# Taking the constant products out of the norms and the quantised feed-forward of an eight-core transformer kernel

### Which function is being tuned?

```python
h = tok(x)                                   # embeddings, [256 tokens, 256]
h = h + L0_attn(layernorm(h))                # causal, 16 heads of 16, low-rank terms
h = h + L0_ffn(layernorm(h))                 # quantised, see below
h = h + L1_attn(layernorm(h) * g + b)        # wide attention, 16 heads of 64
h = h + L1_tower(layernorm(h))               # six layers: local attention + feed-forward

def fp4_linear(x, w):                        # blocks of 16 along the last dim
    return einsum('bsk,nk->bsn', fp4_quant_dequant(x), fp4_quant_dequant(w))
def L0_ffn(x):                               # 256 -> 704 -> 256
    h = silu(fp4_linear(x, w_gate)) * fp4_linear(x, w_up)
    return fp4_linear(h, w_down)
```

### Which lines change?

All uses of `keep_warm` disappear: the four norms that had 2, 2 and 1 constant products after mean, variance and spreading have none (and no PSUM bank for them), and the four places in the feed-forward lose theirs (12 x 1, 5, 4 and 8 products). Nothing else is touched.

```diff
--- before.py
+++ after.py
@@ -47,7 +47,7 @@
 QK_SCALE = 8.0
 PROBS = 3
 EPS = 1e-5
-WARMING = (2, 2, 1)
+WARMING = (0, 0, 0)
 IN_COLS, OUT_COLS = KD * 3 * INNER, INNER // P * D
 L0_QK_COLS, L0_V_COLS, L0_OUT_COLS = KD * 2 * L0_INNER, KD * D, L0_INNER // P * D
 L0_COLS = L0_QK_COLS + L0_V_COLS + L0_OUT_COLS
@@ -1702,17 +1702,13 @@
         begin(pe, weights_ready)
         for f in range(n_up):
             turn_weights(f)
-            keep_warm(pe, gu_ps[:, 3, 0:S], ident, tokens(src, 0), 1)
         turn_xq(0)
         gate_up(0)
-        keep_warm(pe, x_ps[:, 0, 0:S], ident, tokens(src, 0), 5)
         for f in range(n_up, len(fills)):
             turn_weights(f)
         turn_xq(1)
         gate_up(1)
-        keep_warm(pe, x_ps[:, 1, D:D + S], ident, tokens(src, 0), 4)
         down(0)
-        keep_warm(pe, x_ps[:, 1, D:D + S], ident, tokens(src, 0), 8)
         down(1)
 
     @ph.scalar
```

### What did one profiled run look like?

One profiled execution on the slowest core, in us unless ns is written; L12 is line 12 of the kernel. 1 busy time (PEld: TensorE's weight loads), 2 busy tenths in 40 slices (PEclk: granted clock), 3 DMA queues, 4 the chain that ended last, 5 costly groups with the idle time before them and its releaser, 6 DMA issues.

```text
span 586.5 us, 11983 instructions; the slowest of 8 cores (582.5 to 586.5 us)
## 1 busy us (share of the span) xinstructions
PE 548.7 (94%) x4362; PEld 410.7 (70%) x4362; DVE 372.8 (64%) x1234; ACT 321.7 (55%) x972; POOL 171.9 (29%) x206
## 2 busy tenths in 40 slices
PE   6989779888999789999999999999999999999997
PEld 2568556575566545798579856996689658975796
DVE  3277774642654359835994589538963798269833
ACT  1227924202555326963687358844885379527962
POOL 1031340001000048313651257106711572137300
PEclk9999999997999899999999999999999999999999
DMA  6980000004400004180408140623145132604100
GB/s 144 310 287 9 2 1 0 2 0 144 144 2 0 1 8 166 29 288 8 154 20 272 45 154 19 232 84 127 47 133 183 40 134 78 231 1 154 38 1 19
DMA packets 17577, 54.38 MB, mean 93 GB/s; under 512 B 11191, under 2 KB 12991, under 8 KB 14959
## 3 DMA queue, kind: packets, MB, share of 16 engines
q1 hardware_dynamic: 17519, 53.62, 27.9%
HBM read 50.20 MB, written 0.26 MB: 86 GB/s over the span
## 4 chain that ended last, share of the span: by engine, by line
PE 85%; DVE 6%; ACT 5%; issue 2%; POOL 1%; DMA 1%; SPq 1%; DVEq 0%; POOLq 0%; ACTq 0%
PE lay_proj_ps L846 5%; PE lay_proj_ps L858 5%; PE lay_turn_ps L973 5%; PE lay_val_ps L919 4%; PE lay_score_ps L885 4%; PE lay_turn_ps L869 4%; PE lay_pt_ps L899 4%; PE lay_proj_ps L932 4%; PE lay_acc_ps L932 4%; PE lay_acc_ps L846 4%; PE lay_score_ps L846 3%; PE lay_acc_ps L981 3%; PE lay_proj_ps L973 3%; PE lay_proj_ps L981 3%; PE lay_pt_ps L858 2%; PE lay_score_ps L973 2%
## 5 line engine op out<-in xcount | busy, mean ns | idle before, releaser
L1236 POOL TENSOR_TENSOR lay_rnorm<-lay_rnorm,expo 128x8 f32<-128x8 f32 x48 | 86.0, 1791 | 4.0
L1039 ACT ACTIVATE lay_probs<-lay_probs,lay_neg_max 128x128 f32<-128x128 f32 x192 | 74.4, 395 | 1.7 <-DVE lay_neg_max L1111 1.7
L1111 DVE CUSTOM_DVE_ANT_0 lay_probs<-lay_score_ps,local_mask,lay_rnorm 128x128 f32<-128x128 f32 x192 | 54.8, 347 | 5.3 <-PE lay_score_ps L885 5.3
L1240 POOL TENSOR_TENSOR lay_qk<-lay_qk,lay_rnorm 128x256 f32<-128x256 f32 x48 | 32.0, 668 | 54.5 <-DVE lay_qk L1157 53.3
L232 POOL TENSOR_TENSOR tower_norm_rstd<-tower_norm_var,expo 128x2 f32<-128x2 f32 x5 | 3.9, 774 | 149.0 <-DVE tower_norm_var L227 102.5
L1135 DVE TENSOR_REDUCE lay_ssq<-lay_sq 128x8 f32<-128x512 f32 x48 | 32.6, 680 | 17.5 <-ACT lay_sq L1022 17.5
L1039 ACT ACTIVATION_READ_ACCUMULATOR lay_probs<-lay_probs,lay_neg_max 128x1 f32 x192 | 37.3, 194 | 0.0
L1250 POOL TENSOR_TENSOR lay_rstd<-lay_var,expo 128x1 f32<-128x1 f32 x12 | 6.6, 550 | 103.2 <-DVE lay_var L1172 103.2
L1119 DVE TENSOR_TENSOR lay_probs<-lay_probs,lay_inv_sum 128x512 f32<-128x512 f32 x48 | 34.3, 714 | 1.6
L869 PEld LDWEIGHTS lay_turn_ps<-ident,lay_qk 128*128 128x128 f32 x192 | 22.6, 140 | 16.9 <-issue 13.5
L846 PE MATMUL lay_proj_ps<-att,xr 128*128 128x512 f32 x72 | 33.9, 593 | 0.0
(11 more groups left out here) (276 smaller groups left out, 1336.0 us busy)
## 6 DMA issues: line engine op xcount, KB each, us to landing
att<-in_w SPq DMA_DIRECT2D x5, 3072.0 KB, 13.3
w_ff<-in_w_ff SPq DMA_DIRECT2D x6, 2176.0 KB, 8.6
att<-in_w SPq DMA_DIRECT2D x5, 1024.0 KB, 5.6
tower_l<-in_l_w SPq DMA_DIRECT2D x1, 4096.0 KB, 28.6
att<-in_w SPq DMA_DIRECT2D x1, 4096.0 KB, 15.9
lay_v_shift<-lay_v_sb SPq DMA_DIRECT2D x24, 128.0 KB, 2.3
tower_raw<-in_w_quant SPq DMA_DIRECT2D x1, 2240.0 KB, 17.5
tower_spare<-in_l_w SPq DMA_DIRECT2D x1, 1792.0 KB, 9.9
```

The source lines that it names most:

```text
L1039: act.activation(probs[:, b % SLOTS, u, j, :], probs[:, b % SLOTS, u, j, :], ACT.Exp, bias=neg_max[:, b % SLOTS, u, j:j + 1], scale=-1.0, ...
L1111: dve.tensor_tensor_reduce(probs[:, b % SLOTS, u, j, :], score_ps[:, j, u * P:(u + 1) * P], mask[:, t, :], rnorm[:, g, t, head:head + 1], ...
L1236: pool.tensor_tensor(rnorm[:, g, t, :], rnorm[:, g, t, :], expo[:, :], ALU.pow).then_inc(rnorm_ready.sem, 1)
```

### How fast was the old version?

| what | value |
|---|---|
| time, median of 3 | 588.69 us |
| profiled execution: time, span of its slowest core | 588.3 us, 586.5 us |
| spans of the 8 cores | 582.5 to 586.5 us |
| mean granted clock of the 8 cores | 0.967 to 0.991 |
| busy: PE, PEld, DVE, ACT, POOL | 94%, 70%, 64%, 55%, 29% |
| constant products on core 1: norms, gate/up fills, rest of the feed-forward | 40, 24, 34 matmul records, medians 379, 380, 378 ns |
| gate/up fills on the chain (core 1) | 88.31 to 97.29 us |
| down fills on the chain (core 1) | 105.14 to 108.38 us |
| tower layers | from 210 us to the end |

### What was expected?

The prediction took TensorE to bound the kernel, its constant products being partly filler: 588.7 us less 8.7 saved plus 11 of clock cost (14 less 3 absorbed) gave 591.0 us, range 583.5 to 597.0.

### Faster or slower?

New time over old: 1.0085, so slower.

The kernel without its constant products takes 593.56 us (median of 4 runs, 592.94 to 593.87) against 588.54 us before (median of 4): 5.0 us more, a ratio of 1.0085 with a 95% interval of 1.0069 to 1.0101. The profiled execution took 593.87 us, its slowest core 592.1 us. In the last four experiments, and in the executions of the kernel before beside them, some executions were slowed on one or two dies; every time and ratio given is of undisturbed ones.

A forecast was written before the change was run, and what follows sets the result against it.

The forecast's parts named there:

- a discount of 3 us: Whole kernel: less waiting absorbs some of the 14 us clock cost, say 3 us, leaving 11 us.
- 14 us of cost of the lower clock: All four norms, feed-forward and dense work behind: half clock without fillers costs 14 us in sum.
- 8.7 us of saving: Feed-forward products taken off TensorE's chain save 7.7 us, with about 1 us more in the first norm.
- a saving of 1 us in norm 0: First norm: removing its constant products saves about 1 us.
- 2.6 forecast: Feed-forward: twelve gate/up fills without a constant product behind each take about 6.4 us, saving 2.6 us.
- 5.1 us were to be saved: Feed-forward behind the fills: 2.2 us after the first gate/up block, 1.5 after the second, 1.4 in the last block.
- 5 us to be lost by the clock: Feed-forward at half clock: the two gate/up blocks lose 4 us, the last down products 1 us.
- the 1 us given to them: Last down products of the feed-forward: the lower clock costs 1 us.
- The fills were to lose about what they save: Norm 1 and up fills: half clock costs 2.5 us, against 2.6 us saved in the fills.
- Norm 3 was to cost 1.5 us: Norm 3 and its projection: half clock without fillers costs 1.5 us.
- Norm 4 with the first layer was to cost 3: Norm 4 and the first tower layer's projection: half clock without fillers costs 3 us.
- The strongest rival in the prediction: Feed-forward holds its clock, only two norms lose theirs: cost 4 us, 584 us in all; faster by over 0.2% had 0.30.

The follow-up runs named there:

- the last four experiments: Norm 4 refilled in the changed kernel, 589.67 us; in the kernel before: one-column norm fillers, 592.66 us; norm 4 bare, 1.0034; norms 0, 1, 3 bare, 2.7 us more.

### Why the prediction had the direction and missed the size

The prediction was 591.0 us (583.5 to 597.0), slower with a chance of 0.58; the kernel took 593.56 us. Direction and range held, but 5.0 us were lost where 2.3 were forecast.

**The main cause.** Without their 20 constant products TensorE falls from 2.4 to 1.2 GHz within the norms, and the dense work right behind them pays. (In norm 0 it was at 1.2 GHz on part of the cores already.) With the constant products taken out of the norms alone the kernel took 593.44 us, as slow as with the whole change; with those of the feed-forward alone taken out it took 588.19 us beside 588.12 before. The clearest place is norm 4: the product that spreads the norm's scale went from 0.71 to 1.24 us, and the four tower projections behind it from 2.00 to 3.80. In the kernel before, this product ran fully at half clock in 5 of 32 cases (four norms on eight cores) and partly in 2, in the kernel after in all 32. A product in each gap is not enough: with the norms' constant products one column wide the kernel took 592.66 us, as slow as with none. What TensorE did: from the first mean product of norm 4 to the first tower projection it was busy for 5.15 of 7.0 us, at a granted clock of 1.00, and without the constant products for 3.40 of 7.5 us, at 0.79. The Trainium skill, TensorE: Matmul & The Clock Gate, "What's actually happening", says that "the default state is throttled, and activity releases the throttle"; the trace of norm 4 agrees.

**The step that failed: a discount of 3 us.** The prediction put 14 us of cost of the lower clock against 8.7 us of saving, which is +5.3 us or 594.0. Then it took 3 us off the cost, because "less waiting absorbs some", with no row behind it, and came to 591. The time by stage has any such absorption in it already, and it shows no 3 us: the stages' medians add up to 3.4 us, the median core's span grew by 4.0, the kernel's time by 5.0. Some was absorbed. On core 0 the 32 projection records of the first attention ran for 3.84 us at full clock and 6.06 at half, 2.2 more, and the stage with norm 1 became 1.0 longer, as VectorE's quantising of weights had been on the chain there; that is 1.2 us. On the same core the second four tower projections ran for 2.99 us where 1.72 is full clock, and the tower layers became no longer by it than core 1's, 1.8 us on both; that is 1.3 us. But core 1, the slowest in both profiled executions, had none at these two places: its first attention with norm 1 became 1.1 us longer, 0.56 of it in the projections (6.21 to 6.77) and 0.53 in norm 1's spreading product, and its second four tower projections were at full clock again. There, norm 4 lost 0.53 + 1.80 = 2.3 us and the two stages together 2.4.

**Why the kernel lost more than its median core.** The metric takes the slowest core. On core 1 the stretch from the last down product through norm 3 took 11.1 us, where the median core took 10.0, and the wide attention behind it 67.0 us where the median core took 65.4: it ran its first 5.7 us at half clock, against 3.8 on the same core before, and its first 16 projection records took 6.54 us, against 5.55.

**A second term that failed: a saving of 1 us in norm 0.** The prediction counted about 1 us saved there, and 2 us lost in norm 0 and the projections behind it. Core 1 was at half clock in norm 0 already in the kernel before. Its chain:

```profile
31.54 2.07 PE norm_norm_ps L201 x4
...
41.61 6.21 PE attn_score_ps L359 x32
```

and in the kernel after:

```profile
30.94 2.09 PE norm_norm_ps L201 x4
...
41.01 6.77 PE attn_score_ps L359 x32
```

From the first mean product to the first projection this is 10.07 us in both, so nothing was saved; six of the other cores had taken 9.26 to 9.67 us before, and all eight took 10.07 or 10.08 after. The clock of the window of the same stretch in the kernel before says otherwise:

```profile
38.00:45.00 7.00, 6.17 (x22) 4.63 (x22) 6.51 (x12) 1.32 (x3) 4.08 (x2) 1.00 0.54 185
```

A mean of four records in 2.07 us, against 1.15 in norm 1, is half clock, whatever the window says. On core 0 the projections' records (durations min/median/max in ns) tell both states. Before:

```profile
L359 PE MATMUL attn_score_ps<-tower_xn,tower_spare x32: 275/275/377, 39.7 to 43.3; 128*128 128x128 f32 x32
```

After:

```profile
L359 PE MATMUL attn_score_ps<-tower_xn,tower_spare x32: 273/421/579, 39.8 to 45.6; 128*128 128x128 f32 x32
```

By these medians five of eight cores entered the first attention at full clock before, none after. The Trainium skill warns on the same page, under "Seeing it yourself", that trace events of the clock have been observed to be unreliable. Here the window lies before the first clock record of core 1's trace, and the durations decide.

**The feed-forward came out as forecast in sum, but not in its split.** (Stage times here are medians over the eight cores.) The twelve fills without constant products took 8.1 us in place of 10.4 where the norms kept their fillers, 2.3 saved against 2.6 forecast. From the first gate/up product to the last down product 5.1 us were to be saved and 5 us to be lost by the clock; the stage went from 31.3 to 30.8. On core 1 the first gate/up block cost 1.56 us more (6.56 against 5.00) and the last down products 2.85 (6.39 against 3.54), 4.4 together, which with 5.1 saved leaves 0.7. The second gate/up block lost nothing (5.01), and the down products lost more than the 1 us given to them.

**Norm 1 with the fills, norm 3, norm 4.** The fills were to lose about what they save; they went from 10.4 to 10.5 us. Norm 3 was to cost 1.5 us and cost 1.3 (8.7 to 10.0 for the median core). The prediction called norm 3 sparse even with its constant products, from a window in which TensorE was busy for 5.21 of 6 us at half clock; that window holds the projections behind the norm, and on seven of eight cores norm 3's spreading product still ran at full clock before the change. Norm 4 with the first layer was to cost 3 and cost 0.6 + 1.8 = 2.4. So the sum without the discount, 594.0, lies near the measured 593.56 in part by luck: the saving in norm 0 that did not come and the costs that came out smaller cancel.

**The strongest rival in the prediction** was that the feed-forward is dense enough to hold its clock and only two norms lose theirs, 584 us. It did not hold: with the constant products of the norms kept and those of the feed-forward taken out, the clock still fell inside the feed-forward, and the time stayed at 588.19 us.

### What carries over to other kernels?

Products that nobody reads can be free or costly, and the chain of waits tells which: the norms' 20, mostly in gaps that another engine ends, were worth 5 us here; the feed-forward's 29, ahead of needed work, cost their length and were worth nothing in the kernel's time, while the median core was 2.1 us faster without them. Judge them one place at a time, by what the next dense block takes (2.00 or 3.80 us for the same four products), and fill a gap with full-width products, since 40 one-column records changed nothing. When the terms of a sum have rows and a discount on them has none, leave the discount out. Read the clock from the duration of a known product before believing a clock row that reads 1.00.

### What did the runs show of the hardware that was not expected?

- Weight loads in the gaps did not keep the clock up here: with constant products one column wide the 40 weight-load records of 128x128 were still there (median 310 ns), and norm 4's spreading product took 1.23 us, as with none.
- The clock fell without a long idle gap. In norm 4 without constant products TensorE's longest wait was 1.8 us. The waits of TensorE from 205 to 216 us on core 1 of the kernel after (waited for, total us, times, longest us):

```profile
PE norm_norm_ps L242 <- ACT tower_norm_diag L237: 1.8, 1, 1.8
PE norm_norm_ps L218 <- ACT tower_norm_sq L212: 1.4, 1, 1.4
```

- The clock of the same program differs from core to core: with the norms filled and the feed-forward bare, cores spanned 580.3 to 586.3 us in one execution. The median core gained 2.1 us over the kernel before, and the metric, which takes the slowest, nothing.
